# Attention with a split probability matrix: another order of VectorE's work within an item

**Profile.** How to read it: one execution, slowest core, us unless ns; L and a number is a source line. 1 busy time by engine, 2 the same in 40 slices (tenths; PEclk the granted TensorE clock), 3 DMA queues, 4 the chain that set the end, 5 groups by cost and what they waited for, 6 DMA issues and landing times. The chain is left out here.

```text
span 2391.0 us, 43720 instructions
## 1 busy us (share of the span) xinstructions
PE 1918.0 (80%) x16840; PEld 1437.0 (60%) x16840; DVE 1967.0 (82%) x3270; ACT 1510.2 (63%) x2231; POOL 627.3 (26%) x914
## 2 busy tenths in 40 slices
PE   0311348898989898989874899999999999999978
PEld 0211247777777676777752466666666666666655
DVE  5997147778787877777865499999999999999997
ACT  4422236666767676767655477777777778777773
POOL 1233625555545555554411000000000000000001
PEclk9655679999999998999986999999999999999998
DMA  4255373838383746565603000000000000000000
GB/s 135 98 124 169 75 141 89 167 89 171 99 170 97 154 110 141 117 143 117 145 18 141 1 6 11 6 11 6 16 11 6 16 11 6 11 6 11 11 1 15
DMA packets 198436, 171.50 MB, mean 72 GB/s; under 512 B 23093, under 2 KB 194054, under 8 KB 197014
## 3 DMA queue, kind: packets, MB, share of 16 engines
q1 hardware_dynamic: 192097, 163.74, 29.0%
q0 software_dynamic: 4608, 4.66, 0.7%
q10 hardware_dynamic: 1525, 0.31, 0.1%
HBM read 98.26 MB, written 70.36 MB: 71 GB/s over the span
## 5 line engine op out<-in xcount | busy, mean ns | idle before, releaser
L1647 PE MATMUL L<-W2S,E 128*128 128x384 f16 x2112 | 524.6, 328 | 22.0 <-DVE low L1732 11.7
L1649 PE MATMUL L<-W2S,E 128*128 128x192 f16 x2112 | 519.5, 247 | 0.0
L1718 DVE TENSOR_TENSOR E<-E,SP 128x3072 f16<-128x3072 f16 x242 | 434.4, 1799 | 0.0
L981 DVE SCALAR_TENSOR_TENSOR PTL<-TB,PTH 128x512 f16<-128x512 f32 (+1 forms) x496 | 299.7, 612 | 102.4 <-ACT PTH L974 96.0
L956 ACT ACTIVATE P<-S,least 128x512 f32<-128x512 f32 x408 | 278.1, 682 | 133.1 <-DVE P L1005 130.9
L1626 PE MATMUL L<-E,W1S 128*128 128x384 f16 x1056 | 346.0, 328 | 15.3 <-DVE E L1718 12.5
L974 ACT ACTIVATE PTH<-TB 128x512 f16<-128x512 f32 (+1 forms) x496 | 266.2, 537 | 137.8 <-PE TB L766 125.2
L1627 PE MATMUL L<-E,W1S 128*128 128x384 f16 x1056 | 345.9, 328 | 0.0
L1628 PE MATMUL L<-E,W1S 128*128 128x384 f16 x1056 | 345.8, 327 | 0.0
L1005 DVE TENSOR_SCALAR_CACHE_REDUCE P<-S,least_tail 128x512 f32<-128x512 f32 x408 | 301.6, 739 | 17.6 <-issue 17.2
L1647 PEld LDWEIGHTS L<-W2S,E 128*128 128x128 f16 x2112 | 207.5, 98 | 163.6 <-DVE E L1718 15.0
(11 more groups left out here) (265 smaller groups left out, 4136.8 us busy)
## 6 DMA issues: line engine op xcount, KB each, us to landing
skew_dram<-U SPq DMA_DIRECT2D x64, 480.0 KB, 5.9
Z<-skew_dram SPq DMA_DIRECT2D x64, 480.0 KB, 4.4
QKS<-parts_dram SPq DMA_DIRECT2D x288, 98.4 KB, 5.2
parts_dram<-XP SPq DMA_DIRECT2D x24, 590.6 KB, 4.7
ST<-in_L_ffn_w_dram SPq DMA_DIRECT2D x4, 1536.0 KB, 18.5
ST<-in_L_ffn_w_dram SPq DMA_DIRECT2D x2, 3072.0 KB, 16.9
w_dram<-W2S SPq DMA_DIRECT2D x2, 3072.0 KB, 13.5
W2S<-w_dram SPq DMA_DIRECT2D x2, 3072.0 KB, 13.7
```

The lines of the kernel that those rows point to most:

```text
L981: nc.vector.scalar_tensor_tensor(PTL[0:rows, k % 2, 0:cols], turned_bank(k, rows, cols), PSCALE, PTH[0:rows, k % 2, 0:cols], ALU.mult, ALU ...
L1647: nc.tensor.matmul(L2[:, o:o + 2 * D], E[:, slot(u, m), 0, k, t], w, start=(m == 0 and k == 0), stop=False)
L1649: last = nc.tensor.matmul(L2[:, o + D:o + 2 * D], E[:, slot(u, m), 1, k, t], W2S[:, :, m * CP + k, 0, :], start=False, stop=last_k)
L1718: nc.vector.tensor_tensor(out, at, by, ALU.mult).then_inc(basis_ready, 1)
```

**Old kernel.**

| what | value |
|---|---|
| time, median of 3 runs | 2392.56 us (2387.18 to 2392.66) |
| profiled execution, its own time | 2392.79 us |
| its span | 2391.0 us |
| busy, whole span: PE, DVE, ACT, POOL | 1918.0, 1967.0, 1510.2, 627.3 us |
| busy of PE, DVE, ACT, POOL in 620 to 740 us, about one batch of attention | 104.03, 95.10, 79.41, 63.46 us of 120 |
| granted clock in that stretch | 0.97 |

**Reference program.**

```
# x: (8, 750, 192) f32; token selection keeps T = 525 tokens of each batch, then
h = h + attention(layernorm(h))       # 12 heads of 16, relative positions clipped at 16
h = h + kan_ffn(layernorm(h))         # two spline layers, 192 -> 512 -> 192
# attention, one batch and head:
attn_scores = einsum('bhtd,bhsd->bhts', q, k)
rel_scores  = einsum('bhtd,tsd->bhts', q, rel_pos_emb[clip(s - t, -16, 16) + 16])
attn = softmax((attn_scores + rel_scores) * HEAD_DIM ** -0.5)
out  = einsum('bhts,bhsd->bhtd', attn, v) @ out_w.T + out_b
```

**Patch.** In each item VectorE's order becomes: the shift of a tail and the minimum of step n+2, then the low part of item k, then the output read where one is due, then the jobs. Before, an item began with the low part of item k-1, then the output read, the minimum and the jobs. The read-outs are tied to the same items as before.

```
             def turn(b, more):
                 for k in range(ITEMS):
                     gi, h6, n = ITEM[k]
-                    if k >= 1:
-                        split_low(dve, b, k - 1)
-                    elif follows(b):
-                        split_low(dve, b - 1, ITEMS - 1)
+                    if h6 is not None:
+                        for g in range(NG):
+                            if LAST[g][0] == n + 1:
+                                shift_tail(dve, b, g)
+                        if n + 2 < STEPS:
+                            dve_max(dve, b, n + 2)
+                        elif more:
+                            dve_max(dve, b + 1, n + 2 - STEPS)
+                    split_low(dve, b, k)
                     if k >= 2 and ITEM[k - 2][1] is None:
                         read_out(dve, b, ITEM[k - 2][0])
                     if k == 1 and follows(b):
                         read_out(dve, b - 1, NG - 1)
                     if h6 is None:
                         continue
-                    for g in range(NG):
-                        if LAST[g][0] == n + 1:
-                            shift_tail(dve, b, g)
-                    if n + 2 < STEPS:
-                        dve_max(dve, b, n + 2)
-                    elif more:
-                        dve_max(dve, b + 1, n + 2 - STEPS)
                     for kind, j, base, of in jobs_at(b, n):
                         if kind == "O" and j == 0:
                             dve.wait_ge(hres_ready.sem, hres_ready.at(b - 1, 0))
...
                 if not more:
-                    split_low(dve, b, ITEMS - 1)
                     read_out(dve, b, NG - 1)
                     dve.wait_ge(hres_ready.sem, hres_ready.at(b, 0))
```

**After the run.** The edit cost 1.5% of the run time.

| kernel | median us (range) | ratio to the kernel before, 95% interval |
|---|---|---|
| before | 2389.87 (2385.3 to 2392.66) | 1 |
| after | 2426.95 (2418.68 to 2427.41) | 1.015 [1.0126, 1.0174] |

A forecast was written before the change was run, and what follows sets the result against it. In attention, some 890 us, no engine was taken as full: TensorE waits for late low parts, VectorE for high parts. Gains of 23 us less costs of 7 and 3 us gave net 13 us less, 2379 us, range 2358 to 2398.

The forecast's parts named there:

- jobs moved behind a wait, priced at three microseconds: In attention, VectorE must wait for a high part where it did a job meanwhile: a cost of 3 us.
- The rival: VectorE's wait for the high part, 0.77 us, added at six jobs of each batch: 37 us, about 2413 us; slower 0.20.
- Five, eight and ten microseconds: TensorE's shorter waits for low parts: 5 us at token statistics, 8 us at result statistics, 10 us behind other jobs.
- The wait behind the statistics of the attention result: These statistics cost TensorE 1.29 us each; the low part going first was to save 1 us each, 8 us.
- The 4.02 us behind the statistics of the next tokens: TensorE stood 4.02 us while statistics waiting for tokens held the low part; moving its 0.67 us gains 5 us.
- The cost at a batch's start: TensorE waits for the last output read, now behind one more minimum and low part: 10 us, of which 7 counted.

**Why the prediction was wrong.**

**Forecast and outcome.** 2379 us was forecast, 2427 us measured, 37 us slower than before instead of 13 us faster. The range ended at 2398 us, 29 us short.

**The main cause.** VectorE's jobs (splits, tail-score reads, the last output read) now stand behind a low part that itself waits for ScalarE's high part. Their results come later to the engines that wait for them. Three runs show that this costs by itself. With only the three splits of queries and keys moved behind the low part, the kernel before took 2411.55 us, 0.75% slower [0.52, 0.98], half of the change's loss. With the last output read alone put ahead again in the changed kernel it took 2410.46 us (1.0083, from 1.015), with the tail-score reads alone put ahead again 2412.07 us (1.0093). By stretches of a batch (51 steps), steps 31 to 40, where two of the splits lie, took 2.5 of the 4.7 us that a batch lost, seven times.

**The step that failed: jobs moved behind a wait, priced at three microseconds.** The prediction said that VectorE must wait for a high part where it did a job meanwhile, and counted 3 us. Apart from the output read at a batch's start it put nothing for those who wait for the moved jobs. The splits alone cost 18 us. The trace before had it: the key split filled the time of ScalarE's high part, and ScalarE was itself next in line for the split. The job was treated as something that delays the low part, not as a link of another chain.

**The rival came near in size, partly by luck.** The prediction gave 0.20 to a slower kernel, through VectorE's wait for the high part added at six jobs a batch, and 2413 us. That wait did grow, from 93.6 to 191.5 us, but its sum is not the loss. In the seven batches 43 us of the growth lie in the few steps where TensorE itself stands for the next tokens, 23 us in a stretch that took no longer than before, and 5 us in steps 31 to 39, where the kernel lost 18 us. What the wait does is to start the job later.

**The gain could not be kept.** Five, eight and ten microseconds were counted for a low part that comes earlier, 23 us. TensorE's wait for low parts fell by 20 us (80.5 to 60.8), but that the sizes agree is in part chance, as the single terms went differently. The wait behind the statistics of the attention result was 1.29 us before and 1.48 us after in the same batch, not 1 us less. The 4.02 us behind the statistics of the next tokens went, and 4.29 us appeared in that batch at the transpose of those tokens. By step 18 of a batch TensorE needs the next batch's normalised tokens, and these come through output projection, residual, token load, statistics and GpSimd's scaling, a chain that the new order did not shorten. From the start of a batch to that point it took 45.87 us before and 46.49 us after, and TensorE's wait for the tokens rose from 13.5 to 30.4 us. With the chain shortened by leaving out four fifths of one GpSimd scaling, both orders gained, the old one 23 us and the new one 37 us, and the gap fell from 1.5% to 1.0%, nearly all of what remained lying in steps 31 to 40.

**A cost that was left out: the clock.** The prediction had no term for it. From the token transpose to step 22 TensorE was at the low level for a part of the way in all seven batches after (granted 0.53 to 0.69) and in three of seven before; the way took 5.94 instead of 4.52 us. From step 31 to the next batch it fell to the low level at least once in every batch after and in none before. There 42.8 us were needed, where batches of the same order with the reads put back took 41.5 us when they kept the full clock, and the kernel before took 40.1 us. An estimate from these stretches: at the full clock the first of them would take 4.17 us in the new order (as with the shortened chain) and 3.80 us in the old one, so the low level costs about 1.05 us more a batch there than before, and 1.3 us behind step 31, together half of the 4.7 us. At least behind step 40 the low spells come with the late jobs: with the splits alone moved, in the kernel before, the clock fell there in every batch too (0.85 to 0.92). No run changed the clock alone.

**The cost at a batch's start was right in kind.** The last output read behind one minimum and one low part more was counted at 7 us. TensorE's wait for it rose from 1.6 to 10.5 us. With this read alone put ahead again the medians differ by 16 us, the profiled executions by 7 us in attention, so the 7 us were at the low end.

**What stays open.** The causes overlap, and their sizes do not add up. The splits put back alone in the changed kernel gave nothing measurable (1.0136 against 1.015), though steps 31 to 40 became 0.9 us shorter in each batch; GpSimd's part of the split still met the tail shifts (36.7 us, 25.6 before). Splits, tail-score reads and end read together left 0.67%, and the two reads without the splits left 0.59%. That several jobs in the last third of a batch are each late enough to hold it, so that undoing one leaves the next, would fit this but is not shown. Which of the value reads, the value mask, statistics, projections and remaining output reads holds the last 0.67% was not tried.

**What to carry to other kernels.**

Where an engine takes its instructions in order, a job ahead of a waiting instruction can be free filler; put behind it, it begins only when that wait ends. Before moving it, ask who waits for the job's own result (here ScalarE for the split, TensorE for the spare bank and the tokens) and not only whom it delays. And before a gain is summed over a loop, find the next place in each turn where something from outside the moved order must arrive: if its time from the turn's start is the same, what is won ahead of it becomes idle time there. A wait that doubles is a place to look and not yet a cost; how long the stretch around it takes, and at which granted clock, says what it costs. When an undo from the new side gives nothing, doing the part alone from the old side can still show its cost.

**What was not expected of the hardware.**

A VectorE instruction on 128x78 elements took 0.23 us alone and 1.98 us when it began inside GpSimd's 2.18 us subtraction, ending with it (660.47 + 1.98 against 660.17 + 2.18 us). In the kernel before it was the key split that was held, 2.36 us where the same split took 1.23 us on average after. The Trainium skill (SBUF — State Buffer, section "SBUF: two separate sides") says that a VectorE instruction with two SBUF inputs and a GpSimd instruction that reads SBUF contend for a port pair, which the one that starts first holds for the whole instruction. Both held instructions have two such inputs, and the trace agrees. Moving a job by one place in VectorE's order thus changed which instruction was held: 12.6 us more on the tail shifts, 8.0 us less on that split, 3.7 us more on the value mask (4.2 to 7.9 us).

TensorE fell to the low clock without a long pause: in the 5 us before the fall at 662.0 us it was busy 3.79 us, and its longest wait was 1.04 us. In the kernel before, busy 3.92 us in the 5 us from 655 us on, it kept the full clock.
